# First layer of a two-layer fp32 attention kernel: a new order of the opening, of GpSimd's setup work, of the next layer's weight loads, and of VectorE's ticks

## The edit

In the opening, the loads of tokens and weight of batches 2 and 3 move ahead in SyncE's order, the LoRA factors and the output weight move back into the ticks, VectorE splits the weights of batches 1 and 2 whole (`early_split`; before, GpSimd split batch 2's), ScalarE copies the first tokens, GpSimd zeroes the second of two buffers, and TensorE makes the first scores before it begins batch 2's product. The masks of the second layer, in one block at tick 5 before, are made one by one at ticks 12 to 29, the tables at 31 to 44, positions and angles ahead of the ticks. The second layer's first weights are loaded from tick 46, both kinds of a chunk in one tick, every third tick; before, one piece in every tick from 50. In a tick VectorE first copies P^T and then takes the maximum, and does the rest after; it copies seven of eight steps (five before). The split of O moves to GpSimd as a whole.

```diff
-        FACTORS_AT = (3, 5, 7)
-        EVICTED_BY_ACT = (1, 5, 6)
+        FACTORS_AT = (2, 4, 6, 8)
+        MASKS_AT = (12, 13, 15, 20, 21, 23, 28, 29)
+        TABLES_AT = (31, 36, 39, 44)
+        WEIGHTS_AT = 46
+        EVICTED_BY_ACT = (6,)
...
 sync_program:
             load_x_t(1)
             load_lora_weight(1)
-            load_lora_factor(0)
+            e.dma_start(lens_i[:, :], I["lens"].partition_broadcast(P)).then_inc(ev("ld_small"), 16)
+            e.dma_start(inv_freq[:, :], I["inv_freq"].partition_broadcast(P)).then_inc(ev("ld_small"), 16)
             load_gate()
-            load_lora_factor(1)
+            load_x_t(2)
+            load_lora_weight(2)
             store_kT(0)
-            e.dma_start(wo_raw[:, :, :], I["w_o1"]).then_inc(ev("ld_wo"), 16)
+            for part in range(2):
+                store_qT(0, part)
             load_kT(0)
             for part in range(2):
-                store_qT(0, part)
-            load_x_t(2)
-            for part in range(2):
                 load_qT(0, part)
-            load_lora_weight(2)
...
+            load_x_t(3)
+            load_lora_weight(3)
+            load_lora_factor(0)
             for n in range(TICKS):
...
-                k = n - (8 * (B - 2) + 2)
-                if 0 <= k < 2 * C:
-                    load_weight(0, k // 2, k % 2)
+                k = n - WEIGHTS_AT
+                if k % 3 == 0 and 0 <= k < 3 * C:
+                    for kind in range(2):
+                        load_weight(0, k // 3, kind)
...
 pool_program:
+            def zeros():
+                e.memset(f32(kbd[1][:, :, :, :]), 0.0).then_inc(ev("po_zero"), 1)
+                e.memset(f32(qst[1][:, :, :]), 0.0).then_inc(ev("po_zero"), 1)
...
-            def oT_low(b):
-                e.wait_ge(ev("ac_oT"), b + 1)
+            def split_oT(b):
+                e.wait_ge(ev("dv_on"), b + 1)
                 since(e, "pe_wo1", b)
+                e.tensor_copy(oT_h[:, :], on[:, :]).then_inc(ev("po_oT"), 1)
+                e.wait_ge(ev("po_oT"), 2 * b + 1)
                 e.tensor_tensor(oT_l[:, :], on[:, :], f32(oT_h[:, :]), ALU.subtract).then_inc(ev("po_oT"), 1)
...
             constants()
-            split_wo1()
-            split_lora_weight(2)
+            zeros()
+            positions()
+            angles()
             for n in range(TICKS):
...
+                if n == 5:
+                    split_wo1()
...
-                if n == 5:
-                    masks()
-                if n == 13:
-                    angles()
-                if s == 4 and 2 <= b < 6:
-                    table(b - 2)
-                k = n - (8 * (B - 2) + 2) - 2
-                if 0 <= k < 2 * C:
-                    split_weight(0, k // 2, k % 2)
+                if n in MASKS_AT:
+                    mask(MASKS_AT.index(n))
+                if n in TABLES_AT:
+                    table(TABLES_AT.index(n))
+                k = n - WEIGHTS_AT - 3
+                if k % 3 == 0 and 0 <= k < 3 * C:
+                    for kind in range(2):
+                        split_weight(0, k // 3, kind)
...
 vector_program:
+            def early_split(b):
+                cols = token_cols(b)
+                e.wait_ge(ev("ld_lw"), 16 * b)
+                since(e, "pe_cond", b)
+                e.tensor_copy(lw_h[:, :, :], lw_raw[:, :, :]).then_inc(ev("dv_lw"), 1)
                 x_high(b)
-            def second_split():
...
+                e.wait_ge(ev("dv_xh"), b)
                 e.tensor_tensor(xT_l[:, :, cols], xr[:, :, :], f32(xT_h[:, :, cols]), ALU.subtract)\
                     .then_inc(ev("x_split"), 1)
+                e.wait_ge(ev("dv_lw"), b)
                 e.tensor_tensor(lw_l[:, :, :], lw_raw[:, :, :], f32(lw_h[:, :, :]), ALU.subtract)\
                     .then_inc(ev("lw_split"), 1)
...
             hT_low(0)
+            early_split(1)
             kT_low(0)
-            second_split()
             qT_low(0)
-            lora_factor(0)
             hT_low(1)
+            early_split(2)
             kT_low(1)
-            lora_weight_high(2)
             max1(0)
             for n in range(TICKS):
                 b, s = divmod(n, 8)
-                if s == 0 and 0 <= b - 2 < B:
-                    residual1(b - 2)
+                if 0 <= n - STEP_LAG < STEPS and (n - STEP_LAG) % 8 not in EVICTED_BY_ACT:
+                    pT1_out(n - STEP_LAG)
+                if s == 3 and b + 2 < B:
+                    hT_low(b + 2)
+                if n + 1 < STEPS:
+                    max1(n + 1)
+                if s == 0:
+                    if 0 <= b - 1 < B:
+                        inverse1(b - 1)
+                    if 0 <= b - 2 < B:
+                        residual1(b - 2)
...
-                if n + 1 < STEPS:
-                    max1(n + 1)
-                if 0 <= n - STEP_LAG < STEPS and (n - STEP_LAG) % 8 not in EVICTED_BY_ACT:
-                    pT1_out(n - STEP_LAG)
-                if s == 0 and 0 <= b - 1 < B:
-                    inverse1(b - 1)
...
 scalar_program:
             kT_high(1)
+            sines()
             for n in range(TICKS):
...
-                    if 0 <= b - 1 < B:
-                        oT_high(b - 1)
...
 tensor_program:
             k1T(0)
+            cond(1, 0)
             q1T(0)
-            lora_factor(0)
-            cond(1, 0)
             cond(1, 1)
...
             k1T(1)
+            scores1(0)
             cond(2, 0)
-            scores1(0)
             for n in range(TICKS):
```

More of the change, by code:

```diff
@@ L138, in build_program @@
         key_no = acc_flat[:, 6 * AN:6 * AN + CACHED]
-        leff = acc_flat[:, 7 * AN:8 * AN]
+        leff = [acc_flat[:, AN * k:AN * (k + 1)] for k in (7, 4)]
         LH = LFLAT // 2
@@ L244, in staged @@
             return flat(kv[m % 2][:, :, :]) if m < PIECES1 else rows_in[:, :]
-        ZEROED = {"gate": 1, "vp": 4, "kbd, qst": 8}
+        ZEROED = {"gate": 1, "vp": 4, "kbd, qst 0": 6, "kbd, qst 1": 2}
         CONSTANT = {"ident 0": 1, "ident": 2, "causal 0": 3, "causal": 4, "iota": 6}
@@ L296, in store_lora_factor @@
                     e.dma_start(dst.rearrange("j b n -> (j b) n")[:, LH * half + 512 * k:LH * half + 512 * (k + 1)],
-                                leff[64 * k:64 * (k + 1), :]).then_inc(ev("st_leff"), 16)
+                                leff[m % 2][64 * k:64 * (k + 1), :]).then_inc(ev(f"st_leff{m % 2}"), 16)
             def store_table(n):
@@ L319, in load_kT @@
                 e.wait_ge(ev("st_kT"), 32 * (b + 1))
-                e.wait_ge(ev("dv_zero"), ZEROED["kbd, qst"])
+                e.wait_ge(ev(("dv_zero", "po_zero")[b % 2]), ZEROED[f"kbd, qst {b % 2}"])
                 since(e, "pe_s1", 8 * (b - 1))
@@ L347, in load_cache @@
                     e.wait_ge(ev("st_tab"), 64)
-                    e.wait_ge(ev("st_leff"), 128)
+                    for k in range(2):
+                        e.wait_ge(ev(f"st_leff{k}"), 64)
                     e.wait_ge(ev("pe_leff"), 4)
@@ L455, in sync_program @@
                     store_kT(b + 1)
[L456 to L459, removed]
                 if s == 1 and b + 1 < B:
@@ L470, in sync_program @@
                     load_x(b)
+                if n == 1:
+                    load_lora_factor(1)
+                if n == 3:
+                    e.dma_start(wo_raw[:, :, :], I["w_o1"]).then_inc(ev("ld_wo"), 16)
                 if s == 5 and b + 4 < B:
@@ L473, in sync_program @@
                     load_lora_weight(b + 4)
-                if n in FACTORS_AT:
-                    m = 1 + FACTORS_AT.index(n)
+                if n - 1 in FACTORS_AT:
+                    m = FACTORS_AT.index(n - 1)
                     store_lora_factor(m)
[L477 to L480, removed]
+                    if m < 2:
+                        load_lora_factor(m + 2)
+                if n == 4:
+                    e.dma_start(qw[:, :], I["q_norm_w"].partition_broadcast(P)).then_inc(ev("ld_norm"), 16)
+                    e.dma_start(kw[:, :], I["k_norm_w"].partition_broadcast(P)).then_inc(ev("ld_norm"), 16)
+                if n == 6:
+                    load_x(0)
+                    load_x(1)
+                if n - 1 in TABLES_AT:
+                    store_table(TABLES_AT.index(n - 1))
                 if s == 4 and 0 <= b - 2 < PIECES1:
                     store_rows(b - 2)
-                k = n - (8 * (B - 2) + 2)
-                if 0 <= k < 2 * C:
-                    load_weight(0, k // 2, k % 2)
+                k = n - WEIGHTS_AT
+                if k % 3 == 0 and 0 <= k < 3 * C:
+                    for kind in range(2):
+                        load_weight(0, k // 3, kind)
                 if n == STEPS - 5:
@@ L553, in split_lora_weight @@
                     .then_inc(ev("lw_split"), 1)
-                e.wait_ge(ev("dv_xh"), b + 1)
+                e.wait_ge(ev("dv_xh"), b)
                 e.tensor_tensor(xT_l[:, :, cols], xr[:, :, :], f32(xT_h[:, :, cols]), ALU.subtract)\
```

(64 more changed lines are left out.)

## The program it belongs to

```python
# 8 batches of 128 tokens, D = 512, all float32
h = einsum('bsi,boi->bso', x, cond_weight[ids])          # a weight per batch, 512 x 512
q, k, v = h @ wq, h @ wk, h @ wv                         # 32 query heads, 8 key heads, 16 wide
p = softmax(where(causal, q @ k.T * 0.25, lowest))       # a 128 x 128 square per head
x = x + (p @ v) @ wo                                     # end of the first layer
# second layer: projections of 128-wide heads with RMS norm and rotary tables (from lens),
# attention over 512 cached keys from pages (masked by lens) and 128 new ones, output projection,
# and a feed-forward product with effective factors A_eff = gate @ lora_A, B_eff = gate @ lora_B
x = x + ffn(attn2(x, ...), ...)
```

## Where the time went without the edit

| | |
|---|---|
| median time of 3 runs | 1423.77 us |
| the profiled execution's own time | 1422.82 us |
| its span | 1420.9 us |
| TensorE busy (of the span) | 1327.3 us (93%) |
| GpSimd busy | 1010.9 us (71%) |
| VectorE busy | 981.1 us (69%) |
| ScalarE busy | 877.6 us (62%) |
| mean granted TensorE clock | 0.978 |
| TensorE busy from 0 to 60 us | 31.7 of 60 us |

### Its profile

How to read it: one execution, slowest core, us unless ns; L and a number is a source line. 1 busy time by engine, 2 the same in 40 slices (tenths; PEclk the granted TensorE clock), 3 DMA queues, 4 the chain that set the end, 5 groups by cost and what they waited for, 6 DMA issues and landing times.

```text
span 1420.9 us, 29450 instructions
## 1 busy us (share of the span) xinstructions
PE 1327.3 (93%) x7824; PEld 1133.5 (80%) x7824; DVE 981.1 (69%) x2655; ACT 877.6 (62%) x2581; POOL 1010.9 (71%) x1522
## 2 busy tenths in 40 slices
PE   4688987699999999999999999999999999999998
PEld 3566765588888888888888888888888888888876
DVE  5356673577777777777777777777777777777742
ACT  3468777466666666666666666666666666655531
POOL 1595414588788878887788788878877887778820
PEclk9898998899999999999999999999999999999999
DMA  6757764244224522442343234323442343232123
GB/s 217 192 147 201 199 152 115 51 127 127 75 61 127 135 62 81 131 105 62 90 128 99 60 92 127 99 67 92 134 102 61 100 137 80 61 70 62 37 40 104
DMA packets 244486, 149.54 MB, mean 105 GB/s; under 512 B 159963, under 2 KB 206427, under 8 KB 243299
## 3 DMA queue, kind: packets, MB, share of 16 engines
q1 hardware_dynamic: 239714, 130.90, 35.7%
q0 software_dynamic: 4608, 16.78, 3.6%
HBM read 118.22 MB, written 29.36 MB: 104 GB/s over the span
## 4 chain that ended last, share of the span: by engine, by line
PE 48%; DVE 18%; POOL 16%; issue 8%; ACT 7%; DMA 3%; SPq 1%; POOLq 0%; ACTq 0%; DVEq 0%
DVE stats L863 5%; PE pair L1504 5%; PE pair L1505 5%; PE pair L1506 5%; ACT sq_junk L1156 5%; PE bank L1463 4%; PE bank L1461 4%; PE bank L1462 4%; PE bank L1529 3%; POOL stats L622 3%; DVE qk L881 3%; POOL stats L619 3%; POOL stats L626 3%; DVE PT_l L928 3%; POOL stats L616 3%
## 5 line engine op out<-in xcount | busy, mean ns | idle before, releaser
L672 POOL TENSOR_TENSOR prob<-prob,stats 128x640 f32<-128x640 f32 x256 | 315.7, 1254 | 50.7 <-DVE stats L923 40.7
L914 DVE CUSTOM_DVE_ANT_0 prob<-pair,key_mask,stats 128x640 f32<-128x640 f32 x256 | 226.0, 884 | 65.3 <-PE pair L1506 65.3
L1195 ACT ACTIVATE prob<-prob,stats 128x640 f32<-128x640 f32 x256 | 213.0, 832 | 85.7 <-DVE stats L914 85.7
L1504 PE MATMUL pair<-KT_h,QT_h 128*128 128x320 f32 x512 | 159.2, 311 | 2.8 <-POOL KT_l L667 2.8
L1505 PE MATMUL pair<-KT_l,QT_h 128*128 128x320 f32 x512 | 159.4, 311 | 0.0
L1506 PE MATMUL pair<-KT_h,QT_l 128*128 128x320 f32 x512 | 159.2, 311 | 0.0
L1202 ACT ACTIVATE PT_h<-bank 128x512 fp32r<-128x512 f32 x214 | 125.3, 596 | 42.6 <-PE bank L1516 42.5
L928 DVE TENSOR_TENSOR PT_l<-bank,PT_h 128x512 fp32r<-128x512 f32 x214 | 142.3, 682 | 1.4 <-ACT PT_h L1202 1.4
L1529 PE MATMUL bank<-PT_h,V_h 128*128 128x512 f32 x256 | 123.6, 483 | 14.5 <-DVE PT_l L928 14.4
L881 DVE TENSOR_TENSOR qk<-bank,tabs 128x512 f32<-128x512 f32 x64 | 44.3, 692 | 125.6 <-ACT sq_junk L1156 125.6
L1516 PE MATMUL bank<-ident,prob 128*128 128x128 f32 x856 | 124.7, 272 | 0.0
(11 more groups left out here) (214 smaller groups left out, 3990.8 us busy)
## 6 DMA issues: line engine op xcount, KB each, us to landing
tabs<-tabs_dram SPq DMA_DIRECT2D x64, 256.0 KB, 4.5
kv<-rows_dram SPq DMA_DIRECT2D x64, 256.0 KB, 5.2
kv<-in_v_cache SPq DMA_DIRECT2D x1024, 16.0 KB
rows_dram<-rows_in SPq DMA_DIRECT2D x28, 512.0 KB, 3.3
wst<-in_w_qkv SPq DMA_DIRECT2D x32, 384.0 KB, 4.3
wost<-in_w_o SPq DMA_DIRECT2D x32, 256.0 KB, 3.2
lw_raw<-in_lora_w SPq DMA_DIRECT2D x7, 1024.0 KB, 7.4
qst<-qk_dram SPq DMA_DIRECT2D x48, 128.0 KB, 4.3
```

What stands on the lines that cost most here:

```text
L672: e.tensor_tensor(prob[:, h, :], prob[:, h, :], inv2[:, h:h + 1].broadcast_to([P, KEYS]), ALU.mult)\
L914: e.tensor_tensor_reduce(out=prob[:, h, :].rearrange("p (a k) -> p a k", a=2), in0=pair[h % 2][:, :, 0:KEYS // 2], in1=key_mask[:, b, :].r ...
L1195: e.activation(prob[:, h, :], prob[:, h, :], ACT.Exp, bias=nm2[:, h:h + 1], scale=-1.0, accum_out=sum2[:, h:h + 1]).then_inc(ev("ac_exp2"), 1)
L1504: e.matmul(o, QT_h[:, hc], KT_h[:, ks2], start=True, stop=False)
```

## Measured

Run time went down by 1.1%.

| | before | after |
|---|---|---|
| median time | 1423.75 us | 1408.67 us (4 runs, 1404.93 to 1410.91) |
| ratio to before | | 0.9889 (95% interval 0.9866 to 0.9912) |
| the profiled execution's own time | 1422.82 us | 1410.91 us |
| its span | 1420.9 us | 1409.1 us |
| TensorE busy | 1327.3 us (93%) | 1327.6 us (94%) |

The kernel became 15.1 us faster, 1.1%. The profiled execution of after is the slowest of its four runs, so its trace shows 11.8 us of span gained and not 15.

What follows compares the result with a forecast made beforehand. The prediction took three waits in the first layer (opening, masks, next layer's weight loads) to hold the whole chain. With VectorE's order, 12 + 4 + 6 + 1 = 23 us: 1423.8 - 23 = 1401 us, range 1390 to 1412.

Steps and rivals of the forecast that it cites:

- The opening: Start of the first layer: batch 2's weight loaded and split earlier, first scores at about 41 us, 12 us sooner (8 to 15).
- The masks: GpSimd's block of eight masks, ending at 83.5 us, delays the inverse sums; spread over later ticks it saves about 4 us.
- The tail: Next layer's weight loads, 207.39 to 231 us: started four ticks earlier they run in the background, saving some 6 us.
- VectorE's order: VectorE's ticks in the steady stretch: the order matters less, at most 1 us saved per batch, about 1 us in sum.
- The way to the other side: VectorE's copies ahead of the maximum cost each batch 4 us, 32 against 22 us won: about 1434 us; chance of slower 0.03.
- The second layer, taken as unchanged: Everything after the first layer's about 257 us: unchanged, so the time moves only by what the first layer gains or loses.

## Review

### Why the prediction was right, and where it was not

Predicted were 1401 us in a range of 1390 to 1412, with 0.94 for faster; measured were 1408.67 us. The direction and the range held. The gain was put at 23 us and is 15. The sum came into its range although two of its four terms failed and a third was too large: a term counted as 1 us, with what came beside it, brought 4.

**Main cause.** TensorE reaches the same work 9.7 us earlier behind the opening (the transposition of batch 1's Q starts at 44.24 us against 53.89), because the weight of batch 2 is loaded ahead of Q's round trip through memory and TensorE's wait of 8.96 us for that weight's split is gone; and this lead reaches the end, because the eight masks no longer keep GpSimd from the inverse sums of batch 0. Each is needed. With the loads, the split and the scores of the opening put back, that mark came at 51.80 us and the kernel took 1418.84 us; by the ratios to the kernel before, measured beside each, this is 9.3 us more than the changed one. With the masks put back in one block, the first scores still came at 40.59 us (40.66 in the changed kernel), but batch 0 ended at 94.19 us in place of 80.08 us, and the kernel took 1420.78 us, by the ratios 9.5 us more. The two effects do not add up to the gain: the block of masks costs so much here behind an early opening and behind the split of the output weight, which the change moved into the same ticks.

**The opening, 12 us expected by first scores at about 41 us.** The mark came as forecast, at 40.66 us, and TensorE waited 4.04 us there for Q's load, so the round trip was the next limit, as the prediction had it. But the gain is 9.7 us and not 12: the prediction took the whole distance between the first scores of the two kernels as time saved, and 2.7 us of it are the half product of batch 2 that the change only moves from ahead of the scores to behind them.

**The masks, 4 us expected from spreading them.** Wrong at this place: between the transposition of batch 1's Q and the end of batch 0 the changed kernel did not win 4 us but lost 1.2 (35.8 against 34.7 us). The step that failed was to count what the block of masks had cost without pricing what the change put into the same ticks: one more product of the LoRA factors (1.08 us), two of their four loads, and the load of the output weight, which the opening had carried before. TensorE's wait of 5.68 us for the inverse sums is gone, as forecast, and a wait of 4.15 us for a factor's load has come, in a stretch from 60 to 70 us where the DMA share is 0.99 at 348 GB/s. With two factor loads left out, VectorE waited 4.88 us for a factor's store in the same place; with two factors left out altogether, it waited 6.56 us for the tokens of batch 4. These two kernels ended batch 0 at 79.10 and 77.71 us (80.08 us in the changed kernel), 1.0 and 2.4 us earlier. How much of the lost lead is the factors' stays open: with the second layer's weight loads one tick later, an edit far behind batch 0, batch 0 ended at 82.30 us, so marks of single traces move by as much. The two kernels took 1404.45 and 1405.92 us, by the ratios (0.9859 and 0.9856 against 0.9889) 4 to 5 us less than the changed one, but over half of the lead that their traces have on the changed kernel's at the second layer's first scores arises behind batch 0, where nothing was altered. The Trainium skill, page "DMA: Bandwidth & Descriptors", section "Specifications", gives about 358 GB/s as the limit of device memory for one core. The mean of 348 GB/s lies just under it; but from 67.5 to 70 us the same trace has 394 GB/s, so this figure is not shown here to be the limit.

**The tail, 6 us expected from loading the weights earlier.** Wrong in size: 0.7 us in the profiled execution (63.78 against 64.51 us from batch 4 to batch 7), 2.5 us in the mean of the six kernels traced with these loads. The failed step was "the loads run in the background". A load of the second chunk waits for the split of the first, and SyncE, which takes its program in order, holds everything behind it: the store of Q of batch 7 went out at 192.93 us, and TensorE waited 5.58 us for that Q. With the loads one tick later, behind Q in the order, this wait was gone and the interval was 60.18 us; but the chunks were then waited for on their own, and the time (1407.77 us) is not measurably different. The old loads were not tried in the new kernel, so the worth of this part by itself stays open; the six intervals, which hold the other changes too, lie 0.7 to 3.7 us below the one of before.

**VectorE's order, 1 us expected.** The term itself was near, the steady ticks were not: from batch 0 to batch 4 the kernel wins 1.0 us per batch, 4.0 us. With the old order and the old share of copies put back, the batch took 23.29 us against 22.94 us, so 1.4 us are the order's and the copies'; the other 2.6 us come from something in the steady ticks for which the prediction had no term and which was not isolated. The clock is not the whole of it: in the changed kernel a batch at a mean granted clock of 0.93 took 23.25 us and the two before it, at 1.00, 23.20 and 23.22 us. The prediction's bound was taken from how long TensorE is idle in 20 us of a steady stretch (3.09 us), which allowed the 1 us per batch, and then counted a single microsecond in sum.

**The way to the other side,** VectorE making each batch wait 4 us longer, did not come: from batch 0 to batch 6 every batch became shorter, and the last took 0.8 us longer (20.95 against 20.11 us).

**The second layer, taken as unchanged.** In the profiled execution it took 2.0 us longer (1158.1 against 1156.1 us). In the traces of the six altered kernels it took 1156.1 to 1157.1 us, so this is not shown to come from the change.

In sum: 9.7 - 1.2 + 4.0 + 0.7 and 0.5 us up to the second layer's first scores make the 13.8 us of the trace there, within rounding.

### What to carry to other kernels

Compare two kernels at a mark that has the same work ahead of it in both: here the first scores came 12.4 us earlier, and 2.7 us of that were a product that now came later. When setup work is moved out of an opening into later steps, price the stretch that it moves into as carefully as the one it leaves: a lead that an opening wins is paid out only if no block on another engine and no full queue stands ahead of the first consumer. In a queue that is issued in order, a prefetch that waits for a buffer is a barrier for all that follows it in the program (here the store of Q stood behind one until 192.93 us); put it behind the urgent transfers of its step. And when one wait is removed and the mark behind it hardly moves, look for the next wait in the same place before the theory is dropped: here waits of 4.15, 4.88 and 6.56 us lay over one another.

### What the runs showed of the hardware that was not expected

A wait cost TensorE twice where its clock fell. In the kernel with the weight loads one tick later, TensorE's timeline and the stretches around it (columns as above) show:

```profile
66.82 1.98 PE L1361 MATMUL pair<-kv,gate_bd 128*64 128x512 f32 x4 [5.90 <-DMA kv<-in_lora_b]
```

```profile
60.00:65.00 5.00, 0.91 (x16) 0.26 (x8) 1.13 (x9) 2.99 (x17) 0.30 (x1) 0.96 1.02 312
65.00:70.00 5.00, 3.18 (x10) 1.57 (x11) 0.81 (x2) 0.00 (x0) 4.92 (x2) 0.50 0.61 195
```

After 5.90 us of idleness the granted clock was 0.50, the lower of its two levels (1.2 of 2.4 GHz), and four matmuls took 1.98 us. The same four, after 4.15 us of idleness in the changed kernel, took 1.08 us; there the clock fell only behind them, to 0.50 from 67.5 to 70 us. The length of the one wait does not order these cases: with VectorE's old order the four took 1.98 us after a wait of only 3.09 us,

```profile
75.23 1.98 PE L1360 MATMUL pair<-kv,gate_bd 128*64 128x512 f32 x4 [3.09 <-DMA kv<-in_lora_b]
```

The Trainium skill, page "TensorE: Matmul & The Clock Gate", section "What's actually happening", says that the clock has only these two states; the 0.50 agrees, and the values between, such as 0.76 from 190 to 210 us, would then be means over both.

Runs of the same work spread more than expected. Batch 0 ended at 80.08 us in the changed kernel and at 82.30 us in the one whose only edit begins at tick 46, and the four runs of the changed kernel lie 6 us apart, from 1404.93 us at a mean clock of 0.988 to 1410.91 us at 0.981.
